# Second expert layer of a fused two-layer model: expert results stored in sorted order and gathered by token

## The chip, the cores and the metric

One NeuronCore of one Trainium2 chip. The metric is the device time of one execution in microseconds (us): the median of several runs for the kernel, and one profiled execution for the trace. PE is TensorE, DVE is VectorE, ACT is ScalarE, POOL is GpSimd, SP is SyncE.

## The reference

The model runs two layers over 16 sequences of 256 tokens of width 128 (4096 tokens). Layer 0 is a Mamba-2 block with a small memory, then a top-1 mixture of experts. Layer 1 is 16-head attention, then a top-2 mixture of experts with a shared expert. Every block is followed by a residual add and a layer norm. The change touches the last block alone:

```python
scores_aE = x_aD @ router_DE                                  # 4096 tokens, 8 experts
topv_aK, topi_aK = jax.lax.top_k(scores_aE, 2)
gates_Ea = sigmoid(masked_aE).T                               # 0 where an expert was not chosen
routed_in_EaD = x_aD[None] * gates_Ea[:, :, None]
h_EaF = silu(einsum(routed_in, w_in_eDF)) * einsum(routed_in, w_swiglu_eDF)
out_EaD = einsum('eaf,efd->ead', h_EaF, w_out_eFD)
out = shared(x) + sum over the experts of out_EaD
x = layernorm(x + out)
```

## The kernel before, in words

The tokens lie on chip as `X`, 32 groups of 128 (`NT`). The function `experts` is called once for each layer, with `choices` = 1 for layer 0 and 2 for layer 1. It does not multiply every token by every expert. Each token's row, scaled by its gate, is **sent** to a place in DRAM that groups rows by expert (`sorted`); each expert's rows are padded to whole tiles of 128, and `USED` = 39 tiles hold all rows of a choice whatever the routing. The place of each token is in `k.POS[:, c, n]`, computed on DVE. Layer 1 has 2 x 39 = 78 tiles (`tiles`), the first choice's 39 and then the second's.

- SP (L1074 to L1097) loads tile g into `XG[:, g % 8]` (L1077) once tile g-8 has been copied out of its slot (`s_xc`).
- PE turns the tile (L1374), multiplies it by its expert's gate and up weights (L1381) and, two tiles later, by the down weights (L1389). It runs ahead of DVE by `AHEAD` = 2 and behind by `BEHIND` = 2 tiles.
- ACT copies weights (L1310) and applies silu (L1316).
- DVE copies the turned tile (L1230) and the token numbers that travel in column 128 of each row into `ID` (L1229), multiplies (L1235) and copies the results to `OG`, which is `ZS[0]` (L1243). `OG` has `RING` = 32 slots.
- POOL sends the rows (`send`, L1103; 32 indirect DMAs for each choice, one per group of 128 tokens) and then, for each tile, scatters the 128 result rows to the places of their tokens in DRAM tensor `by_token` (`give`, L1109; one indirect DMA for each of the 78 tiles).

The way back to the chip: once all 39 tiles of the first choice are scattered, SP loads them as plain rows, two DMAs of 1 MB (L1082), in the middle of the second choice's tile loads. DVE adds them to `ACC` in eight pieces (`first_choice`, L1248), one beside each of the last eight tiles. After the last scatter has landed SP loads the second choice's rows in five groups (`TAIL`, of 8, 8, 8, 4 and 4 token groups; L1088). For each group DVE adds (L1269) and takes the layer-norm statistics (L1272, L1278), POOL computes the inverse root (`rstd`, L1115 and L1119), ACT (and DVE for half of the last group, L1284) normalises (L1328), and SP stores the output (L1096). POOL executes its instructions in the order in which they are written: sends, scatters, `rstd`.

Of the kernel before, what the change touches and what calls it, by code (L numbers as in the profile page):

```python
# [8 lines left out]
ALU = mybir.AluOpType  # L9
# [3 lines left out]
P = 128  # L13
B, T, D = 16, 256, 128
NT = B * T // P
# [14 lines left out]
U32 = mybir.dt.uint32  # L30
# [51 lines left out]
def alone(engine):  # L82

    engine.nop(nofuse=True)
# [901 lines left out]
FLOW = 8  # L986
RING = NT
GROUPS = NT // FLOW
KEPT_W = 4
AHEAD, BEHIND = 2, 2  # L990
USED = (B * T - P) // P + NE
TAIL = [(0, 8), (8, 8), (16, 8), (24, 4), (28, 4)]
PARTS = 2 * UNITS
# [4 lines left out]
def experts(nc, sb, ps, sem, dram, k, layer, choices):  # L998
# [5 lines left out]
    W1, WD, X, ACC = k.W1, k.WD, k.X, k.ACC  # L1004
    XF = k.XF if layer == 0 else k.X
    xs, ys = dram["sorted"][layer:layer + choices], dram["by_token"]
    ZS = [sb(f"ZS{c}", [P, NT, D + 1]) for c in range(choices)]
    OG = ZS[0]
    ID = sb("ID", [P, choices * TILES], U32)
    XG = sb("XG", [P, FLOW, D + 1])  # L1010
    XGT = sb("XGT", [P, FLOW, P])
# [19 lines left out]
    flow, last_c = TILES // FLOW, choices - 1  # L1031
    tiles = choices * USED
    chunks = NT // 4

    s_gu, s_si, s_h, s_dn, s_acc = (sem(f"shared_{n}") for n in ("gate_up", "silu", "h", "down", "accumulated"))
# [4 lines left out]
    s_in = [sem(f"rows_sorted{c}") for c in range(choices)]  # L1040
    s_ld = [sem(f"rows_in{p}") for p in range(FLOW)]
    s_xt, s_xc, e_gu, e_si, e_h, e_dn, s_og, s_wc = (sem(n) for n in (
        "rows_turned", "rows_kept", "e_gate_up", "e_silu", "e_h", "e_down", "e_out", "weights_kept"))
    s_st = [sem(f"row_slot_out{r}") for r in range(RING)]
    s_sum = sem("first_choice_added")
    s_first, s_y = sem("first_choice_back"), [sem(f"group_back{g}") for g in range(len(TAIL))]
# [3 lines left out]
    def bank(p, a=0, z=512):  # L1050
        return ps[:, p * 512 + a:p * 512 + z]

    def outs(tiles, slot):

        return len([g for g in range(tiles) if g % RING == slot])

    def rows4(t, n):
        return t[:, 4 * n:4 * n + 4, 0:D]
# [4 lines left out]
    def counts(c, a=0, z=512):  # L1063
        return ps[:, 3072 + 512 * c + a:3072 + 512 * c + z]

    with nc.Block(no_gpsimd_drain=True) as block:
        @block.sync
        def _(sp):
            if layer == 0:
                load_projections(sp, dram, k)  # L1070
            for c in range(choices):
                sp.wait_ge(s_in[c], 16 * NT)
                for i in range(USED):
                    g = c * USED + i  # L1074
                    if g >= FLOW:
                        sp.wait_ge(s_xc, g - FLOW + 1)
                    sp.dma_start(XG[:, g % FLOW], xs[c][i * P:i * P + P, :]).then_inc(s_ld[g % FLOW], 16)  # L1077
                    if c and i == USED - FLOW:
                        for r in range(RING):
                            sp.wait_ge(s_st[r], 16 * outs(USED, r))  # L1080
                        for h in range(2):
                            sp.dma_start(ZS[1][:, 16 * h:16 * h + 16, 0:D],  # L1082
                                         ys[0][2048 * h:2048 * h + 2048, :].rearrange("(n p) d -> p n d", p=P)
                                         ).then_inc(s_first, 16)
            for r in range(RING):
                sp.wait_ge(s_st[r], 16 * outs(tiles, r))
            for g, (a, n) in enumerate(TAIL):
                sp.dma_start(OG[:, a:a + n, 0:D],  # L1088
                             ys[last_c][P * a:P * a + P * n, :].rearrange("(n p) d -> p n d", p=P)).then_inc(s_y[g], 16)
            if layer == 1:  # L1090
                out = dram["out"].rearrange("b (t p) d -> p (b t) d", p=P)
                for g, (a, n) in enumerate(TAIL):
                    sp.wait_ge(s_x, g + 1)
                    if g == len(TAIL) - 1:
                        sp.wait_ge(s_xd, 1)
                    sp.dma_start(out[:, a:a + n, :], X[:, a:a + n, :]).then_inc(k.s_out, 16)  # L1096
                sp.wait_ge(k.s_out, 16 * len(TAIL))  # L1097

        @block.gpsimd
        def _(pool):  # L1100
            def send(c, n):
                pool.wait_ge(s_z[c], n // 4 + 1)
                nc.gpsimd.indirect_dma_start(out=xs[c], out_offset=bass.IndirectOffsetOnAxis(ap=k.POS[:, c, n:n + 1], axis=0),  # L1103
                                             in_=ZS[c][:, n], in_offset=None).then_inc(s_in[c], 16)

            def give(c, i):
                g = c * USED + i
                pool.wait_ge(s_og, g + 1)
                nc.gpsimd.indirect_dma_start(out=ys[c], out_offset=bass.IndirectOffsetOnAxis(ap=ID[:, g:g + 1], axis=0),  # L1109
                                             in_=OG[:, g % RING, 0:D], in_offset=None).then_inc(s_st[g % RING], 16)  # L1110

            def rstd(g, n):
                p = g % SLOTS
                pool.wait_ge(s_var, g + 1)
                nc.gpsimd.tensor_tensor(MV[:, p, 0:n, 1], MV[:, p, 0:n, 1], k.POWER[:, 0:n], ALU.pow).then_inc(s_plink, 1)  # L1115
                pool.wait_ge(s_plink, g + 1)
                if g >= SLOTS:
                    pool.wait_ge(s_x, g - SLOTS + 1)
                nc.gpsimd.tensor_tensor(NB[:, p, 0:n], NM[:, p, 0:n], MV[:, p, 0:n, 1], ALU.mult).then_inc(s_nb, 1)  # L1119

            for c in range(choices):
                pool.wait_ge(s_pos, c + 1)
                for n in range(NT):
                    send(c, n)
            for c in range(choices):
                for i in range(USED):
                    give(c, i)
            for g, (_, n) in enumerate(TAIL):
                rstd(g, n)

        @block.vector
        def _(dve):
# [93 lines left out]
            def rows_kept(g):  # L1226
                p = g % FLOW
                dve.wait_ge(s_xt, g + 1)
                nc.vector.tensor_copy(ID[:, g:g + 1], XG[:].bitcast(U32)[:, p, D:D + 1])  # L1229
                nc.vector.tensor_copy(XGT[:, p], bank(p, 0, P)).then_inc(s_xc, 1)  # L1230

            def products(g):
# [4 lines left out]
            def out_rows(g):  # L1237
# [3 lines left out]
                else:  # L1241
                    dve.wait_ge(s_st[g % RING], 16 * (g // RING))
                nc.vector.tensor_copy(OG[:, g % RING, 0:D], bank(g % FLOW, 2 * P, 3 * P)).then_inc(s_og, 1)  # L1243

            def first_choice(n):
                if n == 0:
                    dve.wait_ge(s_first, 32)
                nc.vector.tensor_tensor(rows4(ACC, n), rows4(ACC, n), rows4(ZS[1], n), ALU.add).then_inc(s_sum, 1)  # L1248

            for g in range(AHEAD):  # L1250
                rows_kept(g)
# [12 lines left out]
            link = Links(dve, s_link)  # L1264
            for g, (a, n) in enumerate(TAIL):
                p = g % SLOTS
                dve.wait_ge(s_y[g], 16)
                for h in range(a // 4, (a + n) // 4):
                    last = nc.vector.tensor_tensor(rows4(ACC, h), rows4(ACC, h), rows4(OG, h), ALU.add)  # L1269
                link(last)  # L1270
                for t in range(n):
                    last = nc.vector.bn_stats(BN[:, p, t], ACC[:, a + t, :])  # L1272
                link(last)
                if g >= SLOTS:
                    dve.wait_ge(s_x, g - SLOTS + 1)
                alone(dve)
                for t in range(n):
                    last = nc.vector.bn_aggr(MV[:, p, t], BN[:, p, t])  # L1278
                link(last)
                nc.vector.tensor_scalar(NM[:, p, 0:n], MV[:, p, 0:n, 0], -1.0, None, ALU.mult)  # L1280
                nc.vector.tensor_scalar(MV[:, p, 0:n, 1], MV[:, p, 0:n, 1], EPS, None, ALU.add).then_inc(s_var, 1)
            dve.wait_ge(s_plink, len(TAIL))
            for t in range(n // 2, n):
                last = nc.vector.tensor_scalar(X[:, a + t, :], ACC[:, a + t, :], MV[:, p, t, 0:1], MV[:, p, t, 1:2],  # L1284
                                               ALU.subtract, ALU.mult)
# [140 lines left out]
def load_projections(sp, dram, k):  # L1426

    sp.dma_start(k.c("earlier"), dram["wqkv"]).then_inc(k.s_qkv, 16)
    sp.dma_start(k.c("later"), dram["qscale"]).then_inc(k.s_qkv, 16)
    sp.dma_start(k.c("slot")[:, 0:3], dram["bqk"]).then_inc(k.s_qkv, 16)  # L1430
# [809 lines left out]
```

## Time and profile before

| | us |
|---|---|
| median of 3 runs | 1065.31 (1064.55 to 1069.82) |
| the profiled execution, its time | 1064.26 |
| its span, first to last instruction | 1062.4 |
| the 78 tiles of layer 1, on PE | 905 to 1023 |
| the rest of layer 1's experts, after the last tile | 1023 to 1062.4 |

The page shows PE busy 83% of the span, DVE 67%, ACT 48% and POOL 45%. The share of a whole span says little here, as the program is a chain of stages. What is read below is the last stage alone: who is busy in it, and which wait ends last. Starts are in microseconds from the start of the span.

### The profile page before, as it was taken

The page shows a single profiled execution, that of the slowest core. Times are in us where ns is not written, and L with a number is a line of the kernel's source. Part 1 is how long each engine was busy: PE and PEld are TensorE (multiplying, and loading weights), DVE is VectorE, ACT ScalarE, POOL GpSimd, SP SyncE. Part 2 cuts the span into 40 slices and gives each one's busy share as a digit, 9 for nine tenths or more (in the row PEclk, how much of TensorE's full clock was granted, in tenths as well). Part 3 has the DMA queues.
Part 4 walks back from the last instruction along what each step waited for, and adds up shares of the span by engine and source line. Part 5 has one row for each costly group of instructions (what it writes and reads, how often), then busy time and mean ns, then how long its engine had stood idle before and what let it go on. Part 6 is the DMA issues. An engine that isn't in the chain of part 4 may idle for free. (4 is left out here: it accounts for less than half of the span.)

```text
span 1062.4 us, 25235 instructions
## 1 busy us (share of the span) xinstructions
PE 878.1 (83%) x8753; PEld 718.8 (68%) x8753; DVE 714.3 (67%) x1936; ACT 507.1 (48%) x1055; POOL 480.2 (45%) x668
## 2 busy tenths in 40 slices
PE   6699999999986988991668888888886987999940
PEld 5578788888864878991445555555554877999940
DVE  6478889888974664565587777777751356566546
ACT  3344554445531212662636666666664211666524
POOL 4020122112221156564574666676521077777763
PEclk9999999999985589996778999999998688999975
DMA  8420000000000012323672233223100012333515
GB/s 304 175 126 1 0 0 0 0 0 0 0 0 1 13 35 60 91 77 94 161 128 45 48 58 58 50 52 63 34 4 1 0 49 73 96 99 100 172 49 155
DMA packets 65130, 65.75 MB, mean 62 GB/s; under 512 B 12448, under 2 KB 57632, under 8 KB 63984
## 3 DMA queue, kind: packets, MB, share of 16 engines
q1 hardware_dynamic: 52080, 44.13, 15.8%
q0 software_dynamic: 12960, 20.37, 7.2%
q8 instruction: 61, 1.00, 0.4%
q14 instruction: 29, 0.24, 0.1%
HBM read 27.41 MB, written 24.03 MB: 48 GB/s over the span
## 5 line engine op out<-in xcount | busy, mean ns | idle before, releaser
L1762 DVE TENSOR_REDUCE attention_MXA<-ps 128x4 f32<-128x1024 f32 x128 | 154.9, 1223 | 47.4 <-PE ps L1914 47.1
L1829 ACT ACTIVATE XNT<-ps 128x512 f32<-128x512 f32 x256 | 140.6, 596 | 77.6 <-PE ps L1917 76.3
L1109 POOL DMA_INDIRECT by_token<-experts_ZS,experts_ID x117 | 113.0, 965 | 51.9 <-DVE experts_ZS L1243 33.0
L1103 POOL DMA_INDIRECT sorted<-experts_ZS,POS x96 | 94.4, 984 | 91.2 <-DVE POS L1181 62.5
L1381 PE MATMUL ps<-experts_XGT,experts_WC 128*128 128x128 f32 x936 | 125.2, 278 | 0.2 <-DVE experts_XGT L1230 0.2
L1593 POOL DMA_DIRECT2D ROWS<-QK x192 | 108.1, 566 | 35.0 <-issue 10.2
L1381 PEld LDWEIGHTS ps<-experts_XGT,experts_WC 128*128 128x128 f32 x936 | 115.3, 194 | 0.5 <-DVE experts_XGT L1230 0.5
L1905 PE MATMUL ps<-ROWS 50*128 50x256 bf16 x512 | 105.3, 286 | 12.3 <-DMA ROWS<-QK 8.6
L1909 PE MATMUL ps<-ROWS 53*128 53x256 bf16 x512 | 101.3, 276 | 0.7 <-ACT XNT L1829 0.5
L1914 PE MATMUL ps<-SI,DL 64*128 64x64 bf16 x1024 | 97.4, 195 | 0.0
L1917 PE MATMUL ps<-SI,DL 64*128 64x64 bf16 x1024 | 93.7, 190 | 0.0
L1914 PEld LDWEIGHTS ps<-SI,DL 64*128 64x128 bf16 x1024 | 86.2, 99 | 5.6
L451 POOL TENSOR_TENSOR mamba_YSQ<-mamba_YSQ 128x256 f32<-128x256 f32 x16 | 11.8, 734 | 164.6 <-ACT mamba_YSQ L679 164.6
L1917 PEld LDWEIGHTS ps<-SI,DL 64*128 64x128 bf16 x1024 | 83.2, 96 | 3.2
L1943 PE MATMUL ps<-XNT,attention_VSA 128*9 128x256 f32 x1024 | 68.3, 385 | 18.2 <-DVE attention_YAA L1770 16.9
L1905 PEld LDWEIGHTS ps<-ROWS 50*128 50x128 bf16 x512 | 47.6, 95 | 48.4 <-issue 17.3
L1316 ACT ACTIVATE experts_SG<-ps 128x256 f32<-128x256 f32 x117 | 44.8, 383 | 67.5 <-PE ps L1381 65.8
L1243 DVE COPY experts_ZS<-ps 128x128 f32<-128x128 f32 x117 | 34.2, 292 | 62.2 <-PE ps L1389 59.7
L1310 ACT ACTIVATE experts_WC<-W 128x512 f32 x117 | 72.3, 622 | 5.0 <-issue 4.5
L1389 PE MATMUL ps<-WD,experts_HG 128*128 x468 | 71.3, 276 | 1.1 <-DVE experts_HG L1235 1.1
L1341 PE MATMUL ps<-XNT,W 128*128 128x256 f32 x256 | 70.6, 426 | 1.3 <-PEq L924 1.3
L1389 PEld LDWEIGHTS ps<-WD,experts_HG 128*128 128x128 f32 x468 | 61.5, 192 | 1.5 <-issue 1.5
(295 smaller groups left out, 2190.1 us busy)
## 6 DMA issues: line engine op xcount, KB each, us to landing
sorted<-Z SPq DMA_DIRECT2D x3, 2580.0 KB, 13.5
experts_XG<-sorted SPq DMA_DIRECT2D x117, 64.5 KB
ROWS<-QK SPq DMA_DIRECT2D x192, 32.0 KB
ROWS<-QK POOLq DMA_DIRECT2D x192, 32.0 KB, 8.2
W<-w SPq DMA_DIRECT2D x2, 2304.0 KB, 15.6
experts_ZS<-by_token SPq DMA_DIRECT2D x6, 512.0 KB, 5.5
WD<-wd SPq DMA_DIRECT2D x2, 1152.0 KB, 19.8
X<-x SPq DMA_DIRECT2D x4, 512.0 KB, 5.6
```

What stands on the lines that cost most here:

```text
L1103: nc.gpsimd.indirect_dma_start(out=xs[c], out_offset=bass.IndirectOffsetOnAxis(ap=k.POS[:, c, n:n + 1], axis=0), in_=ZS[c][:, n], in_offse ...
L1109: nc.gpsimd.indirect_dma_start(out=ys[c], out_offset=bass.IndirectOffsetOnAxis(ap=ID[:, g:g + 1], axis=0), in_=OG[:, g % RING, 0:D], in_of ...
L1310: nc.scalar.activation(WC[:, g % KEPT_W], W1[:, bass.ds(one, 1), :].rearrange("p a f -> p (a f)"), ACT.Copy).then_inc(s_wc, 1)
L1381: last = nc.tensor.matmul(bank(p, i * P, i * P + P), WC[:, g % KEPT_W, i * P:i * P + P], XGT[:, p], start=True, stop=True)
L1389: last = nc.tensor.matmul(bank(p, 2 * P, 3 * P), HG[:, p, f * P:f * P + P], WD[:, bass.ds(one, 1), f].rearrange("p a f -> p (a f)"), start ...
L1593: engine.dma_start(k.RW[r:r + AD, i, p, :, at], k.QK[64 * hh:64 * hh + 64, i, PAIRS[c][i], cols]).then_inc(s, 16)
L1762: nc.vector.tensor_reduce(MX[:, p].rearrange("p t (b a) -> p b t a", b=2)[:, :, :, m], ps[:, 1024 * (m % 2):1024 * (m % 2) + 1024].rearran ...
L1829: nc.scalar.activation(PR[:, h // 4 % 2, other % 4], bank(1, h), ACT.Exp, scale=BASE[other % 2]).then_inc(s_ex, 1)
L1905: nc.tensor.matmul(o1, k.RW[r1, 0, p1, i1 // 2, x1 * T + t * P:x1 * T + t * P + P], k.RW[r1, 1, p1, i1 // 2, x1 * T:x1 * T + T], start=Tru ...
L1909: nc.tensor.matmul(o2, k.RW[r2, 1, p2, h2 // 2, x2 * T + t * P:x2 * T + t * P + P], k.RW[r2, 0, p2, h2 // 2, x2 * T:x2 * T + T], start=Tru ...
L1914: last1 = nc.tensor.matmul(o1[:, at:at + HROWS], k.DL[d1, 0, m], k.SI[d1, i1 // 2], start=False, stop=(m == 1))
L1917: last2 = nc.tensor.matmul(o2[:, at:at + HROWS], k.DL[d2, 1, m], k.SI[d2, h2 // 2], start=False, stop=(m == 1))
```

## The change

In layer 1 alone (`gathers`), results are no longer scattered. SP stores each tile of `OG` as it is, in sorted order, with a plain DMA (`stored`), 13 tiles behind its loads (`STORE_BEHIND`) and the last 13 and one more after them. POOL fetches the rows by token: 32 indirect gathers for the first choice, addressed by `k.POS`, into `ZS[1]` when the first 39 stores have landed, and 32 for the second choice into `BACK` (the memory of `k.XNT`, free by then) when all stores have landed. SP's loads of `by_token` are gone in layer 1, and so is the `ID` copy on DVE. `rstd` stays behind the gathers in POOL's program. Layer 0 is as it was.

```diff
+STORE_BEHIND = FLOW + AHEAD + BEHIND + 1
...
+    gathers = layer == 1
+    BACK = k.XNT[:].rearrange("p (n d) -> p n d", d=D) if gathers else OG
...
+    def stored(sp, g):
+        sp.wait_ge(s_og, g + 1)
+        i = g % USED
+        sp.dma_start(ys[g // USED][i * P:i * P + P, :], OG[:, g % RING, 0:D]).then_inc(s_st[g % RING], 16)
...
-                    if c and i == USED - FLOW:
-                        for r in range(RING):
-                            sp.wait_ge(s_st[r], 16 * outs(USED, r))
-                        for h in range(2):
-                            sp.dma_start(ZS[1][:, 16 * h:16 * h + 16, 0:D],
-                                         ys[0][2048 * h:2048 * h + 2048, :].rearrange("(n p) d -> p n d", p=P)
-                                         ).then_inc(s_first, 16)
...
+                    if gathers and g >= STORE_BEHIND:
+                        stored(sp, g - STORE_BEHIND)
+            if gathers:
+                for g in range(tiles - STORE_BEHIND, tiles):
+                    stored(sp, g)
+            else:
+                for r in range(RING):
+                    sp.wait_ge(s_st[r], 16 * outs(tiles, r))
+                for g, (a, n) in enumerate(TAIL):
+                    sp.dma_start(OG[:, a:a + n, 0:D],
+                                 ys[last_c][P * a:P * a + P * n, :].rearrange("(n p) d -> p n d", p=P)).then_inc(s_y[g], 16)
...
-            for c in range(choices):
+            def take(c, n, out, signal):
+                nc.gpsimd.indirect_dma_start(out=out, out_offset=None, in_=ys[c][0:USED * P, :],
+                                             in_offset=bass.IndirectOffsetOnAxis(ap=k.POS[:, c, n:n + 1], axis=0)
+                                             ).then_inc(signal, 16)
+
+            if gathers:
+                pool.wait_ge(s_in[1], 16 * NT)
+                for r in range(RING):
+                    pool.wait_ge(s_st[r], 16 * outs(USED, r))
+                for n in range(NT):
+                    take(0, n, ZS[1][:, n, 0:D], s_first)
+                pool.wait_ge(s_gu, PARTS)
+                for r in range(RING):
+                    pool.wait_ge(s_st[r], 16 * outs(tiles, r))
+                for g, (a, n) in enumerate(TAIL):
+                    for t in range(a, a + n):
+                        take(1, t, BACK[:, t], s_y[g])
+            else:
                 for i in range(USED):
-                    give(c, i)
+                    give(0, i)
...
-                nc.vector.tensor_copy(ID[:, g:g + 1], XG[:].bitcast(U32)[:, p, D:D + 1])
+                if not gathers:
+                    nc.vector.tensor_copy(ID[:, g:g + 1], XG[:].bitcast(U32)[:, p, D:D + 1])
...
-                    dve.wait_ge(s_first, 32)
+                    dve.wait_ge(s_first, 16 * NT)
...
-                dve.wait_ge(s_y[g], 16)
+                dve.wait_ge(s_y[g], 16 * n if gathers else 16)
...
-                    last = nc.vector.tensor_tensor(rows4(ACC, h), rows4(ACC, h), rows4(OG, h), ALU.add)
+                    last = nc.vector.tensor_tensor(rows4(ACC, h), rows4(ACC, h), rows4(BACK, h), ALU.add)
```

POOL's program in layer 1's experts, before (line, kind, out<-in, shape, count of equal rows; the first and the last rows of `rstd` close the piece):

```order
L1103 DMA sorted<-experts_ZS,POS 5120x129 x64
L1109 DMA by_token<-experts_ZS,experts_ID 9216x128 x78
L1115 TENSOR_TENSOR experts_MV<-experts_MV,POWER 128x8
L1119 TENSOR_TENSOR experts_NB<-experts_NM,experts_MV 128x8
...
L1115 TENSOR_TENSOR experts_MV<-experts_MV,POWER 128x4
L1119 TENSOR_TENSOR experts_NB<-experts_NM,experts_MV 128x4
```

The same place in the changed program (its line numbers are its own; L1110 is the send, L1122 and L1126 are `rstd`):

```order
L1110 DMA sorted<-experts_ZS,POS 5120x129 x64
L1133 DMA experts_ZS<-by_token,POS 128x128 x32
L1133 DMA XNT<-by_token,POS 128x128 x32
L1122 TENSOR_TENSOR experts_MV<-experts_MV,POWER 128x8
L1126 TENSOR_TENSOR experts_NB<-experts_NM,experts_MV 128x8
```

78 scatters, each of which could go as its tile was done, have become two closed runs of 32 gathers, and `rstd` stands behind both.

SP's program in the same stage, before (loads of tiles, the first choice's way back, the last seven loads, the second choice's way back, the output):

```order
L1077 DMA experts_XG<-sorted 128x129 x71
L1082 DMA experts_ZS<-by_token 128x16x128 x2
L1077 DMA experts_XG<-sorted 128x129 x7
L1088 DMA experts_ZS<-by_token 128x8x128 x3
L1088 DMA experts_ZS<-by_token 128x4x128 x2
```

And in the changed program (L1085 is the load of a tile, L1072 the store of one):

```order
L1085 DMA experts_XG<-sorted 128x129 x14
L1072 DMA by_token<-experts_ZS 128x128
L1085 DMA experts_XG<-sorted 128x129
...
L1072 DMA by_token<-experts_ZS 128x128 x14
L1103 DMA out<-X 128x8x128 x3
```

From the fifteenth tile on, a store stands between every two loads; the two large loads in the middle and the five at the end are gone.

## Rows read from the trace of the kernel before

**Rows 1.** Busy time of each engine in five stretches of the last stage.
```profile
core 0: us, PE busy (x) PEld busy (x) DVE busy (x) ACT busy (x) POOL busy (x), PEclk, DMA share, GB/s
...
950.00:995.00 45.00, 45.00 (x406) 45.00 (x405) 27.37 (x126) 28.47 (x63) 34.02 (x37) 1.00 0.35 99
...
1023.00:1038.00 15.00, 0.00 (x0) 0.00 (x0) 0.00 (x0) 0.00 (x0) 6.70 (x7) 0.57 0.29 85
```
**Rows 2.** The chain that ended last, 998 to 1040: start, us, what.
```profile
998.75 9.10 DMA experts_XG<-sorted
...
1022.68 0.30 DVE experts_ZS L1243
...
1030.84 2.23 DMA by_token<-experts_ZS,experts_ID
1033.85 4.19 DMA experts_ZS<-by_token
...
1038.13 1.30 DVE ACC L1269 x2
```
**Rows 3.** Line 1109, the scatters of both layers: durations in ns, landings.
```profile
L1109 POOL DMA_INDIRECT by_token<-experts_ZS,experts_ID x117: 954/958/1150, 429.6 to 1030.8; - x117
...
DMA to landing us min/median/max: 2.2/2.3/6.6
```
**Rows 4.** POOL in order of time, some of the 78 scatters of layer 1.
```profile
932.70 0.96 POOL L1109 DMA_INDIRECT by_token<-experts_ZS,experts_ID  x1 [0.30 <-DVE experts_ZS L1243]
...
1016.58 1.14 POOL L1109 DMA_INDIRECT by_token<-experts_ZS,experts_ID  x1 [0.30 <-issue]
...
1029.57 0.96 POOL L1109 DMA_INDIRECT by_token<-experts_ZS,experts_ID  x1 [0.30 <-issue]
1030.84 0.96 POOL L1109 DMA_INDIRECT by_token<-experts_ZS,experts_ID  x1 [0.30 <-issue]
```
**Rows 5.** Line 1103, the sends.
```profile
L1103 POOL DMA_INDIRECT sorted<-experts_ZS,POS x96: 954/958/1437, 378.8 to 931.4; - x96
```
**Rows 6.** Line 1593 on POOL, plain DMAs of the attention stage.
```profile
L1593 POOL DMA_DIRECT2D ROWS<-QK x192: 561/561/703, 524.2 to 754.4; - x192
```
**Rows 7.** Line 1077, SP's loads of tiles, 900 to 1063.
```profile
L1077 SPq DMA_DIRECT2D experts_XG<-sorted x70: 319/320/4016, 906.9 to 1005.5; - x70
```
**Rows 8.** DVE in order of time, result copies of tiles 38 and 39 and the first late tile.
```profile
965.66 0.29 DVE L1243 COPY experts_ZS<-ps 128x128 f32<-128x128 f32 x1 [0.57 <-PE ps L1389]
...
967.11 0.29 DVE L1243 COPY experts_ZS<-ps 128x128 f32<-128x128 f32 x1 [0.57 <-PE ps L1389]
...
1005.39 0.28 DVE L1230 COPY experts_XGT<-ps 128x128 f32<-128x128 f32 x1
...
1008.34 0.28 DVE L1230 COPY experts_XGT<-ps 128x128 f32<-128x128 f32 x1
...
1010.41 0.68 DVE L1248 TENSOR_TENSOR ACC<-ACC,experts_ZS 128x512 f32<-128x512 f32 x1
```
**Rows 9.** DMA issues by line, 1040 to 1063: KB, us to landing.
```profile
out<-X SPq DMA_DIRECT2D x3, 512.0 KB, 3.2
out<-X SPq DMA_DIRECT2D x2, 256.0 KB, 2.4
```
**Rows 10.** All engines in order of time, the tail after the scatters.
```profile
1041.21 0.64 DVE L1278 BATCH_NORM_AGGREGATE experts_MV<-experts_BN 128x2 f32<-128x6 f32 x8
...
1042.22 2.04 POOL L1115 TENSOR_TENSOR experts_MV<-experts_MV,POWER 128x8 f32<-128x8 f32 x1 [10.43 <-DVE experts_MV L1281]
...
1044.58 3.18 ACT L1328 ACTIVATE X<-ACC,experts_NB,experts_MV 128x128 f32<-128x128 f32 x8 [23.66 <-POOL experts_NB L1119]
...
1050.05 2.01 POOL L1115 TENSOR_TENSOR experts_MV<-experts_MV,POWER 128x8 f32<-128x8 f32 x1 [1.64 <-DVE experts_MV L1281]
...
1055.66 0.38 DVE L1278 BATCH_NORM_AGGREGATE experts_MV<-experts_BN 128x2 f32<-128x6 f32 x4 [1.78 <-ACT X L1328]
```

More of the change, by code:

```diff
@@ L1077, in _ @@
                     sp.dma_start(XG[:, g % FLOW], xs[c][i * P:i * P + P, :]).then_inc(s_ld[g % FLOW], 16)
-                    if c and i == USED - FLOW:
-                        for r in range(RING):
-                            sp.wait_ge(s_st[r], 16 * outs(USED, r))
-                        for h in range(2):
-                            sp.dma_start(ZS[1][:, 16 * h:16 * h + 16, 0:D],
-                                         ys[0][2048 * h:2048 * h + 2048, :].rearrange("(n p) d -> p n d", p=P)
-                                         ).then_inc(s_first, 16)
[L1085 to L1089, printed above, removed]
+                    if gathers and g >= STORE_BEHIND:
[9 more added lines that the diff above has]
+                                 ys[last_c][P * a:P * a + P * n, :].rearrange("(n p) d -> p n d", p=P)).then_inc(s_y[g], 16)
             if layer == 1:
```

## The prediction, made before the changed kernel was run

> **What bounds the kernel now.** I read first the busy times by stretch, to see which stage the change can move. From 950 to 995 PE is busy 45.00 of 45.00 us at the full granted clock (1.00, which is 2.4 GHz), while POOL is busy 34.02 us [rows 1]: the 78 tiles of the second layer run at PE's pace. That pace is the distance of two result copies, 967.11 - 965.66 = 1.45 us a tile [rows 8]. From 1023 to 1038 no compute engine does anything and POOL issues 7 more scatters [rows 1].
>
> Second, the chain of waits at the end. The last result copy is at 1022.68 and ends at 1022.98. Scatters still follow, as POOL came late to them; the last is issued at 1030.84 and lands 2.23 us later, at 1033.07. SP's load starts at 1033.85, and DVE gets its first group at 1038.13 [rows 2]. So 15.2 us pass between the last result and the first add, and 8.2 of them are scatters that POOL had not got to. Why POOL was late is in its order of time: its first scatter starts at 932.70 because 64 sends stand before it, and from there all 78 follow each other at 0.96 busy and 0.30 between, (1030.84 - 932.70) / 77 = 1.275 us each on average [rows 4], with a median of 958 ns busy [rows 3]. One with nothing beside it takes 1030.84 - 1029.57 = 1.27 us from start to start; a few beside DVE's adds at L1248 are at 1.14 busy [rows 4]. I use 1.265.
>
> Third, an idle time inside the tiles: one tile load of SP is on the chain with 9.10 us [rows 2], and one of SP's issues took 4016 ns where the median is 320 [rows 7]. It stands right behind the two 1 MB loads. PE runs out of tiles: two copies of turned tiles are 1008.34 - 1005.39 = 2.95 us apart, 1.50 more than the pace [rows 8].
>
> **The change, part by part.**
>
> *Stores by SP.* SP issues two DMAs a tile, a load at 0.32 [rows 7] and a store. A store of 128 rows of 512 bytes is like the load, so 0.64 of each 1.45 us: hidden by PE's pace. If it cost 1.13 or more, SP would become the pace; no row is near that. The wait ahead of store g-13 is for a copy that DVE does ahead of the one that releases load g, so it never holds a load. Cost: nothing.
>
> *The ID copy* (DVE) and the scatters during the tiles go. DVE is busy 27.37 of 45 us and waits for PE before each result copy [rows 1, 8]. Gain: nothing, PE covers it.
>
> *The two 1 MB loads* go, and with them the 1.50 us of PE idle. Gain 1.5.
>
> *The first 32 gathers.* The result of tile 38 is copied by 965.66 + 0.29 = 965.95 [rows 8]. SP's store lands after some 2.1 us (a scatter of the same size takes 2.3 [rows 3]; the 256 KB store 2.4 and the 512 KB one 3.2 [rows 9], which continued downward gives 1.8). Then POOL steps over waits that are already met: SP took 1033.85 - 1033.07 = 0.78 us for 18 of these [rows 2], so 1.1 us for 25. POOL starts at about 969.1. No gather is in the trace. The nearest row is the scatter, the same kind of instruction with the same 128 rows: 1.265 us. From below there is POOL's plain DMA at 0.56 [rows 6], from above the longest send, 1.44 busy and 0.30 between, 1.74 [rows 5]. I take the scatter's, since both build 128 row addresses from 128 indices. The last of the 32 is issued at 969.1 + 31 x 1.265 = 1008.3 and lands 2.3 later at 1010.6. DVE needs it at the first add, at 1010.41 before [rows 8], now 1.5 earlier: 1008.9. DVE waits 1.7 us, with rows_kept and products of the next tiles queued behind that wait; PE has about one tile of work in hand, so it loses between 0 and 1.7. I take 1.0. The last result copy then ends at 1022.98 - 1.5 + 1.0 = 1022.5.
>
> *The second 32 gathers.* None may start before the last store has landed: 1022.5 + 2.1 + 0.8 (18 waits) = 1025.4. They take 32 x 1.265 = 40.5 us and nothing covers them but DVE's adds and statistics of the groups as they come. That is the heart of the change: 8.2 us of late scatters, 5.1 us of loads' waiting and flight (1038.13 - 1033.07) are replaced by 40.5 us of issue on one engine. Beside DVE's adds of two on-chip tiles (L1248) scatters took 1.14 instead of 0.96 [rows 4]; with eight such adds in the tail, between 0 and 1.5 us more, I take 1.0. All gathers are issued at 1066.9.
>
> The Trainium skill (SBUF — State Buffer, section Who interferes with whom) says that a DVE instruction with two SBUF inputs contends with a GpSimd instruction that reads SBUF, and that the later one blocks fully. The trace agrees in sign, with 1.14 against 0.96. Full blocking would give up to eight adds of 0.68, 5.4 us, in place of 1.0, and a time of about 1093.
>
> *rstd behind the gathers.* POOL executes in order, so the first inverse root waits for the last gather's issue, though its statistics are ready 25 us earlier (eight gathers, a landing, and the 4.1 us from DVE's first add to the first root in rows 2 and 10, 1025.4 + 10.1 + 2.3 + 4.1 = 1041.9). Before, the tail from the first inverse root to the end of the span was 1062.4 - 1042.22 = 20.2 us. Now the second group is ready too, so ACT normalises two groups back to back. I walk it from the first root at T with the steps of rows 10: 2.4 us from a root to ACT's start, 3.2 for ACT's eight, 1.0 from an aggregate to its root. ACT ends group 0 at T + 5.6 and group 1 at T + 8.8; DVE's third aggregate, released by the first, reaches POOL at T + 6.6, ACT starts group 2 at T + 9.0 and ends it at T + 12.2. That releases the last aggregate at T + 12.3; before it was at 1055.66, 6.7 us from the end [rows 10]. So the tail is 19.0 us, 1.2 less.
>
> **Sum.** 1066.9 + 19.0 = 1085.9 for the span against 1062.4, or +23.5 us. The profiled execution took 1064.26, so 1087.8 for its like; the median of the runs is 1065.31, 1.05 above it, which gives 1088.8. I say **1089**.
>
> **The rivals.** A measurement of this kernel tells 0.5%, 5.3 us, from no change.
>
> *A gather dearer than a scatter* (chance 0.17). At 1.5 us both runs of gathers grow: the first by 7.3, which DVE and then PE wait out in full, the second by 7.5: about 1104. For it: a gather reads DRAM and writes the chip, and no row shows one. Against it: sends and scatters, with different widths and targets, both have 958 ns [rows 3, 5], so the price seems to hang on the count of rows.
>
> *A gather somewhat cheaper* (0.11): if the 0.30 between falls away, 0.96 each, the second run takes 30.7, the first comes in time: 1.0, 9.8 us less and the same tail, about 1078.
>
> *No change* (0.05): a gather costs POOL what its plain DMA does, 0.56 [rows 6]: 1025.4 + 17.9 + 19.0 = 1062.3 for the span, 1065.
>
> *Faster* (0.03): the work of a gather is not on POOL's queue; POOL only hands it on, as SP does in 0.32 [rows 7]. The decisive point is 0.40 us a gather: (1062.4 - 5.3 - 19.0 - 1025.4) / 32. At 0.32 the run takes 10.2 us, DVE's statistics of group 0 are the later ones, at 1025.4 + 8 x 0.32 + 2.3 + 4.1 = 1034.4, the roots start at 1035.7, and the end is near 1054.7, or a time of 1057.6. Against it stand 213 indirect DMAs of this trace, none under 954 ns [rows 3, 5]. The Trainium skill (DMA: Bandwidth & Descriptors, section Anatomy of one DMA) would favour this: it calls descriptor generation small, and says that many descriptors can be emitted before the incremental cost shows. The rows of this case speak against it: 958 ns of POOL for each 128 rows.
>
> *The first choice's return stalls the tiles much more than I say* is part of the dearer gather, as both come from the same price.
>
> **How the numbers follow.** The forecast, a gather like a scatter with my bounds for the stall, the contention and the landing (1085 to 1093), has 0.64. With the two rivals beside it, at 1078 and 1104, the range 1077 to 1104 holds a little over 0.8. Faster 0.03, same 0.05, slower 0.92.
>
> **What would show it.** In the changed profile: (1) 64 POOL indirect gathers with a mean busy time near 0.96 and 1.26 apart; (2) PE idle in the tiles near 1008 of about 1 us, behind DVE's first add waiting for gathers, and no large SP issue; (3) SP's loads and stores at 0.32, never waited for; (4) the last gathers issued at about 1066, more than 40 us after the last matmul, with DVE's first add of the tail near 1038; (5) the first inverse root directly behind the last gather, and 19 us from it to the end. The prediction is wrong if a gather costs POOL under 0.6 or over 1.6 us, or if stores hold the loads and PE idles all through the tiles.

## The result, and the profile after

| | before | changed |
|---|---|---|
| median of 4 runs each, us | 1064.93 (1062.08 to 1069.82) | 1086.61 (1084.63 to 1088.51) |
| ratio | | 1.0201, 95% interval 1.0183 to 1.0219 |
| the profiled execution, its time | 1064.26 | 1088.21 |
| its span | 1062.4 | 1086.4 |

The changed kernel is 2.0% slower, 21.7 us between the medians. The first thing to read is again the busy time by stretch.

```profile
core 0: us, PE busy (x) PEld busy (x) DVE busy (x) ACT busy (x) POOL busy (x), PEclk, DMA share, GB/s
...
950.00:995.00 45.00, 45.00 (x406) 45.00 (x405) 25.42 (x93) 28.47 (x63) 17.62 (x19) 1.00 0.45 119
...
1023.00:1065.00 42.00, 0.89 (x6) 0.52 (x4) 11.43 (x53) 0.00 (x0) 28.02 (x30) 0.55 0.19 52
```

In the tiles nothing that matters changed: PE is still busy 45.00 of 45.00 us, and POOL, which had 34.02 us of work there [rows 1], has 17.62. In the 42 us behind the tiles PE and ACT do nearly nothing, DVE is busy 11.43, and POOL issues 30 DMAs one after the other. Next, the two runs of gathers: durations in ns, first and last start, landings.

```profile
L1133 POOL DMA_INDIRECT experts_ZS<-by_token,POS x32: 940/944/999, 971.9 to 1010.7; - x32
L1133 POOL DMA_INDIRECT XNT<-by_token,POS x32: 940/944/986, 1028.1 to 1066.9; - x32
...
DMA to landing us min/median/max: 2.4/2.5/3.0
```

And POOL in order of time. These rows answer to [rows 4] and to the roots of [rows 10].

```profile
971.89 1.00 POOL L1133 DMA_INDIRECT experts_ZS<-by_token,POS  x1 [37.48 <-DMA by_token<-experts_ZS]
...
1028.14 0.94 POOL L1133 DMA_INDIRECT XNT<-by_token,POS  x1 [16.54 <-issue]
...
1065.63 0.94 POOL L1133 DMA_INDIRECT XNT<-by_token,POS  x1 [0.30 <-issue]
1066.88 0.94 POOL L1133 DMA_INDIRECT XNT<-by_token,POS  x1 [0.30 <-issue]
1067.85 1.68 POOL L1122 TENSOR_TENSOR experts_MV<-experts_MV,POWER 128x8 f32<-128x8 f32 x1
...
1074.12 2.01 POOL L1122 TENSOR_TENSOR experts_MV<-experts_MV,POWER 128x8 f32<-128x8 f32 x1 [2.43 <-DVE experts_MV L1306]
```

A gather keeps POOL busy for 944 ns, with 0.30 to the next: (1066.88 - 1028.14) / 31 = 1.250 us from start to start. The first root starts right behind the last gather. DVE in order of time answers to [rows 8] and to the first add in [rows 2]:

```profile
1010.18 0.28 DVE L1255 COPY experts_XGT<-ps 128x128 f32<-128x128 f32 x1
1013.14 0.69 DVE L1273 TENSOR_TENSOR ACC<-ACC,experts_ZS 128x512 f32<-128x512 f32 x1 [2.68 <-DMA experts_ZS<-by_token,POS]
...
1024.44 0.29 DVE L1268 COPY experts_ZS<-ps 128x128 f32<-128x128 f32 x1 [0.94 <-PE ps L1414]
1039.49 1.29 DVE L1294 TENSOR_TENSOR ACC<-ACC,XNT 128x512 f32<-128x512 f32 x2 [14.76 <-DMA XNT<-by_token,POS]
...
1073.12 0.64 DVE L1303 BATCH_NORM_AGGREGATE experts_MV<-experts_BN 128x2 f32<-128x6 f32 x8 [10.73 <-ACT X L1353]
```

DVE waits 2.68 us for the first choice's gathers at 1013.14. Of this PE feels one idle time, in its order of time:

```profile
1014.70 0.71 PE L1414 MATMUL ps<-WD,experts_HG 128*128 x4 [1.19 <-DVE experts_HG L1260]
```

Last, SP's loads (L1085, both layers) and stores (L1072), answering to [rows 7], with the landing of the stores.

```profile
L1085 SPq DMA_DIRECT2D experts_XG<-sorted x117: 319/320/1591, 420.9 to 1006.1; - x117
```
```profile
L1072 SPq DMA_DIRECT2D by_token<-experts_ZS x78: 319/430/1423, 913.8 to 1024.8; - x78
...
DMA to landing us min/median/max: 1.5/2.1/3.9
```

Where the 24.0 us between the two spans lie, cut at four events that both traces have:

| | before | changed | difference |
|---|---|---|---|
| start to the first result copy of layer 1 | 910.59 | 912.55 | +1.96 |
| from there to the end of the last result copy | 112.39 | 112.18 | -0.21 |
| from there to the first inverse root | 19.24 | 43.12 | +23.88 |
| from there to the end of the span | 20.18 | 18.55 | -1.63 |

The first line is work that the change does not touch. In the traces of the experiments below that start lies between 907.1 and 912.4, so it moves from run to run. The other three lines are the change: +22.0 us, in these two traces. Added to the median before this is 1087.0, and the median measured is 1086.61. I call the last three lines together **the stage**: 151.8 us before, 173.9 now. The experiments are compared by it, as it leaves the drift of the start out.

### The profile page after: what moved, and what is told of

Its sections match the earlier page's. It is cut to its first block and busy times, and to the rows that moved or that the text cites. A ratio compares the mean times of both kernels' runs of the same rounds, so it can differ in the third digit from the quotient of the medians.

```text
span 1086.4 us, 25212 instructions
## 1 busy us (share of the span) xinstructions
PE 879.0 (81%) x8753; PEld 718.8 (66%) x8753; DVE 709.6 (65%) x1858; ACT 507.2 (47%) x1055; POOL 464.9 (43%) x654
## 5 line engine op out<-in xcount | busy, mean ns | idle before, releaser
L1110 POOL DMA_INDIRECT sorted<-experts_ZS,POS x96 | 95.1, 991 | 90.7 <-DVE POS L1205 62.1
L1325 ACT ACTIVATE experts_SS<-ps 128x512 f32<-128x512 f32 x32 | 19.1, 597 | 88.2 <-PE ps L1366 88.2
```

## The experiments

The theory of the prediction: the second choice's 32 gathers start behind the last store, POOL hands out one each 1.25 us whatever the transfer does, and the roots stand behind them. Its rivals, tried in turn: the time is in the first choice's half, in the stall of the tiles, in the position of the roots, in the landing or the traffic of the rows. And one question goes to the reason that I gave for the price: does it hang on the count of rows? All edits are to the changed kernel except the last. Where a diff shows `...`, lines that only follow from those printed are left out: semaphores, waits, loads, the copy of `ID`. Times of the kernel before, run beside them, are 1064.19, 1065.02 and 1066.21.

**1. Which half costs: the first choice alone.** The second choice is scattered and loaded as before.

```diff
...
-                for g, (a, n) in enumerate(TAIL):
-                    for t in range(a, a + n):
-                        take(1, t, BACK[:, t], s_y[g])
+                for i in range(USED):
+                    give(1, i)
...
```

Expected: 

> One part alone: the first choice is stored and gathered as in the change, the second is scattered and loaded as before. Theory (the end is set by POOL's queue, 1.25 us for every indirect DMA of 128 rows): the gathers end near 1011, the 39 scatters behind them take 39 x 1.265 = 49.3 us to 1061, landing, waits and load 7.4 more, then the old tail of 24.3: a span near 1093, a time near 1093. Rival 1 (the first choice's gathers are free, being covered by tiles, and all of the loss is the second choice's): no slower than before, 1065. Rival 2 (what slows is DVE's wait in the tiles): as the change without its tail, about 1067. Scatters run beside DVE's adds here and SP has no 1 MB loads then: if they stay at 0.96 us, the 1.14 us of before came from those loads, if they show 1.14, from the adds.

Measured: 1092.82 us, ratio 1.0267 (1.0249 to 1.0284), stage 180.2. It is slower than the whole change. POOL in order of time shows it, with the end of the gathers, the first scatters and the last of the 39:

```profile
1009.24 0.95 POOL L1140 DMA_INDIRECT experts_ZS<-by_token,POS  x1 [0.30 <-issue]
1010.49 1.00 POOL L1123 DMA_INDIRECT by_token<-experts_ZS,experts_ID  x1 [0.31 <-issue]
...
1013.08 0.96 POOL L1123 DMA_INDIRECT by_token<-experts_ZS,experts_ID  x1 [0.30 <-DVE experts_ZS L1270]
...
1058.62 0.96 POOL L1123 DMA_INDIRECT by_token<-experts_ZS,experts_ID  x1 [0.30 <-issue]
```

The gathers of the first choice hold POOL from the end of tile 38 to 1010, so no scatter of the second choice may go before most of its tiles are done; 39 of them then follow each other, (1058.62 - 1010.49) / 38 = 1.267 us from start to start. The time is POOL's queue behind the last tile, whatever kind of DMA stands in it. None of these scatters took 1.14 us. By the expectation that would lay the long scatters of before on the two large loads; run 10 and the last section show that it does not.

**2. The second choice alone.** The first choice is scattered and loaded in two DMAs of 1 MB as before.

```diff
...
-                for n in range(NT):
-                    take(0, n, ZS[1][:, n, 0:D], s_first)
+                for i in range(USED):
+                    give(0, i)
...
```

Expected: 

> The other part alone: the first choice is scattered and loaded as before, the second stored and gathered. Theory: the last result copy stays within 1 us of both kernels' (PE idles 1.5 us behind the 1 MB loads in place of 1.4 us behind DVE's wait), and 32 gathers and the tail follow it as in the change: same time as the change, 1087 within 2. Rival 2 (the stall of the first choice's return in the tiles matters): several us faster than the change. The gathers' run should again be 40 us.

Measured: 1087.41 us, ratio 1.0218 (1.0200 to 1.0236), stage 173.4 against 173.9. The second choice's half is nearly the whole loss. The first choice's half isn't free, but its parts nearly cancel: without its gathers the tiles take 110.3 us from the first to the last result copy where the changed kernel's take 111.9, but the second choice's gathers start 0.5 us later after the last copy (3.9 against 3.4) and the tail is 0.6 longer (19.1 against 18.55). No trace gives a cause for these two. Against what I had expected of the large loads, the stall of 1.50 us before [rows 8] did not come with them: the turned copies at 1008 are 1.59 apart and not 2.95.

```profile
1008.01 0.28 DVE L1269 COPY experts_XGT<-ps 128x128 f32<-128x128 f32 x1
...
1009.60 0.28 DVE L1269 COPY experts_XGT<-ps 128x128 f32<-128x128 f32 x1
```

**3. The stall of the tiles.** DVE's eight adds of the first choice are moved behind the last tile, where DVE has time.

```diff
-                if choices > 1 and tiles - chunks <= i < tiles:
-                    first_choice(i - tiles + chunks)
             if choices > 1:
+                for n in range(chunks):
+                    first_choice(n)
```

Expected: 

> The changed kernel with DVE's eight adds of the first choice behind the last tile's result copy, where DVE idles 14.8 us, instead of beside the last eight tiles. Theory: PE's idle of 1.4 us at 1013 goes, the last result copy comes 1.5 us earlier, and so does the end: 1085. Rival (the wait is absorbed by PE's work in hand and costs nothing): 1086.6, no difference.

Measured: 1084.25 us, ratio 1.0188 (1.0171 to 1.0205), stage 172.3. From the first to the last result copy 110.17 us pass instead of 111.89: the wait at 1013.14 and the adds together cost the tiles 1.7 us in the changed kernel. Nearly all of it is the wait: run 2, with the adds beside its tiles but no first gathers to wait for, has 110.31.

**4. The price of a gather by its rows.** Half of each of the second choice's gathers is left out.

```diff
-                        take(1, t, BACK[:, t], s_y[g])
+                        nc.gpsimd.indirect_dma_start(out=BACK[0:64, t], out_offset=None, in_=ys[1][0:USED * P, :],
+                                                     in_offset=bass.IndirectOffsetOnAxis(ap=k.POS[0:64, 1, t:t + 1], axis=0)
+                                                     ).then_inc(s_y[g], 16)
```

Expected: 

> The second choice's 32 gathers fetch the rows of partitions 0 to 63 alone (the other half of the result is left out). Theory (POOL pays for each row, 128 rows in 0.94 us): a gather is busy 0.47 to 0.6 us, 0.77 to 0.9 from start to start, the run is 11 to 15 us shorter, about 1073 to 1076. Rival (a fixed price for each indirect DMA): 0.94 busy as before, 1087.

Measured, in two executions: 1085.95 us, ratio 1.0193 (1.0163 to 1.0222), stage 172.4. The line of the halved gathers:

```profile
L1148 POOL DMA_INDIRECT XNT<-by_token,POS x32: 893/901/912, 1028.0 to 1065.3; - x32
```

Half of the rows save 944 - 901 = 43 ns, and 32 of these are 1.4 us of the 1.5 by which the stage is shorter. My reason for the price falls: it is paid for each instruction, hardly for each row.

**5. What makes an indirect DMA dear.** The same 32 transfers of 128 rows by POOL, but plain; rows come in sorted order, so the ordering by token is left out.

```diff
-                        take(1, t, BACK[:, t], s_y[g])
+                        nc.gpsimd.dma_start(BACK[:, t], ys[1][P * t:P * t + P, :]).then_inc(s_y[g], 16)
```

Expected: 

> In place of the second choice's 32 gathers POOL issues 32 plain DMAs of 128 rows in sorted order (the ordering by token is left out). It tells what the index costs. If the price is per row, plain or not: 0.9 to 1.1 us each, the run 5 to 11 us shorter at most. Rival (it is the reading of indices that costs): 0.56 us as POOL's plain DMAs of the attention stage, the run 22 us shorter, 1065.

Measured: 1063.08 us, ratio 0.9981 (0.9967 to 0.9995), stage 151.4, 22.5 less than the changed kernel's. The rows of POOL: the line by durations, and the run in order of time.

```profile
L1148 POOL DMA_DIRECT2D XNT<-by_token x32: 544/547/597, 1024.5 to 1041.2; - x32
```
```profile
1024.49 17.26 POOL L1148 DMA_DIRECT2D XNT<-by_token  x32 [16.35 <-issue]
1041.77 1.69 POOL L1122 TENSOR_TENSOR experts_MV<-experts_MV,POWER 128x8 f32<-128x8 f32 x1
```

Plain, they stand 17.26 / 32 = 0.54 us apart with no gap between. The indices add 1.25 - 0.54 = 0.71 us to each DMA, 22.7 for the 32, which is as much as the change loses. That the two agree is chance: the loss is the 40.0 us of the run less what the old way back took, and that had indirect DMAs of its own. The gain of 0.2% is no version of this kernel, since the rows are not those of the tokens.

**6. The second choice without POOL's DMAs.** SP loads the second choice in five plain DMAs; here too the ordering by token is left out.

```diff
-                for g, (a, n) in enumerate(TAIL):
-                    for t in range(a, a + n):
-                        take(1, t, BACK[:, t], s_y[g])
...
+                for g, (a, n) in enumerate(TAIL):
+                    sp.dma_start(BACK[:, a:a + n], ys[1][P * a:P * a + P * n, :].rearrange("(n p) d -> p n d", p=P)
+                                 ).then_inc(s_y[g], 16)
...
```

Expected: 

> In place of the second choice's 32 gathers SP loads the five groups as plain rows in sorted order (the ordering by token is left out). Theory (the 40 us are POOL's issue and not the DMA engines, the stores or the waits): DVE's first add comes 7 us after the last result copy, the tail is the old one of 24.3 us, the time is near 1056. Rival (the flight of rows that were just stored is what takes long): the adds stay far apart, over 1070.

Measured, in two executions: 1056.61 us, ratio 0.9917 (0.9886 to 0.9948), stage 142.9. DVE's last result copy, and its first add:

```profile
1022.44 0.29 DVE L1268 COPY experts_ZS<-ps 128x128 f32<-128x128 f32 x1 [0.84 <-PE ps L1414]
1029.36 1.29 DVE L1294 TENSOR_TENSOR ACC<-ACC,XNT 128x512 f32<-128x512 f32 x2 [6.63 <-DMA XNT<-by_token]
```

The stores and the way back over DRAM take 6.6 us. So of the changed kernel's stage, 173.9 - 142.9 = 31.0 us are POOL's hand-outs and not traffic or landings: 32.4 less up to the first root, and 1.6 more in the tail, where no two groups are ready together. The path of storing is sound; the price is in ordering by 32 indirect DMAs.

**7. Half as many gathers.** Every other gather of the second choice is left out.

```diff
-                    for t in range(a, a + n):
+                    for t in range(a, a + n, 2):
...
-                dve.wait_ge(s_y[g], 16 * n if gathers else 16)
+                dve.wait_ge(s_y[g], 8 * n if gathers else 16)
```

Expected: 

> Only every other of the second choice's 32 gathers is issued (half of its rows are left out). Theory: the run of gathers halves, 16 x 1.25 = 20.0 us less, and the tail behind it stays 18.6: 1067. Rival (DVE's statistics or the landings set the pace of the tail): under 12 us less.

Measured: 1066.39 us, ratio 1.0010 (0.9993 to 1.0027), stage 153.9. That is 20.0 less for 16 gathers, 1.25 us each. Together with run 4: the rows halved give 1.5 us, the instructions halved give 20.0.

**8. The roots' place.** The roots of the first two groups are put between the gathers, after those of the next group.

```diff
                         take(1, t, BACK[:, t], s_y[g])
+                    if g in (1, 2):
+                        rstd(g - 1, TAIL[g - 1][1])
...
```

Expected: 

> The changed kernel with the inverse roots of groups 0 and 1 issued by POOL between the gathers, behind those of group 1 and of group 2, instead of behind all. Theory (in-order POOL holds statistics that are ready): the gathers end 4.4 us later, but ACT's first two groups (6.3 us) and DVE's third aggregate are done by then, the last three roots follow at 1074.6 to 1077.4, the end is near 1083 in the trace, 3 us less. Rival (the tail is bound by the last group alone, so that the roots only delay the gathers): 4 us slower, 1091.

Measured: 1086.06 us, ratio 1.0210 (1.0193 to 1.0227), stage 172.5. The stage is 1.4 us shorter, half of what I had expected; the medians differ by 0.6, which is within their spread. POOL around the first moved root, and DVE at the adds beside it and at the last aggregate:

```profile
1046.46 1.68 POOL L1122 TENSOR_TENSOR experts_MV<-experts_MV,POWER 128x8 f32<-128x8 f32 x1
1048.22 0.55 POOL L1126 TENSOR_TENSOR experts_NB<-experts_NM,experts_MV 128x8 f32<-128x8 f32 x1
1048.93 1.27 POOL L1133 DMA_INDIRECT XNT<-by_token,POS  x1 [0.17 <-issue]
```
```profile
1048.01 1.30 DVE L1297 TENSOR_TENSOR ACC<-ACC,XNT 128x512 f32<-128x512 f32 x2 [5.93 <-DMA XNT<-by_token,POS]
...
1077.16 0.38 DVE L1306 BATCH_NORM_AGGREGATE experts_MV<-experts_BN 128x2 f32<-128x6 f32 x4 [2.46 <-ACT X L1356]
```

What is behind the last gather gets shorter, from 1086.4 - 1066.88 = 19.5 us to 1083.9 - 1070.62 = 13.3. But the row of gathers, from 1026.8 to 1070.6, has grown by 5.1 us to 43.8: each root takes its own time, and now DVE's adds of the next group (here from 1048.01 to 1049.31) fall on the product and the gather behind it, which take 0.55 and 1.27 instead of 0.20 and 0.94. And the last aggregate waits for ACT to leave the slot that group 2 holds. The roots are a small part of the loss.

**9. Both reorderings, 3 and 8 together**, as the best case for the change.

Expected: 

> Both changes to the order in the changed kernel together: adds behind the last tile, two roots between the gathers. Theory: the gains add, as they lie in different stretches of the same chain: late_adds measured 1084.3 and roots_between 1086.1 against 1086.6, so 1083.8, still 19 us over the kernel before, since the run of 32 gathers stays at 40 us. Rival (reordering can hide the gathers): under 1075.

Measured: 1083.80 us, ratio 1.0166 (1.0145 to 1.0187), stage 170.8. The two gains in the stage, 1.6 and 1.4, add up: 3.1 us. Each of these three rests on one trace. It is still slower than the kernel before, as 32 x 1.25 us remain.

**10. The kernel before, with its adds late.** The edit of run 3, made to the kernel before. It asks whether DVE's adds had made the scatters of 1.14 us, and whether a shorter stretch of tiles would help there.

Expected: 

> The kernel before with DVE's eight adds of the first choice moved behind the last tile's result copy. Theory A (an add of two on-chip tiles that is under way when an indirect DMA starts holds back that DMA's reading of its indices): the five scatters of 1.11 to 1.15 us near 1012 to 1018 become 0.96 and POOL's queue ends 0.9 us earlier; the tiles may end 1.5 us earlier or later, which matters to nobody, as POOL's queue sets the end. The time is 1 us less or the same within 0.3%: 1063 to 1065. Rival B (something else, such as the large loads, lengthened those scatters): they stay at 1.14. Rival C (the tiles set the end of the kernel before, not POOL's queue): 2 us or more less.

Measured: 1065.14 us against 1066.21, ratio 0.9996 (0.9984 to 1.0008), stage 151.3 against 151.8. POOL in order of time, in the same place and beside DVE's block of adds, and that block:

```profile
1013.71 0.96 POOL L1109 DMA_INDIRECT by_token<-experts_ZS,experts_ID  x1 [0.30 <-issue]
...
1025.09 1.35 POOL L1109 DMA_INDIRECT by_token<-experts_ZS,experts_ID  x1 [0.30 <-issue]
1026.74 0.96 POOL L1109 DMA_INDIRECT by_token<-experts_ZS,experts_ID  x1 [0.31 <-issue]
```
```profile
1024.33 5.00 DVE L1248 TENSOR_TENSOR ACC<-ACC,experts_ZS 128x512 f32<-128x512 f32 x8
```

The scatters of 1.11 to 1.15 are gone, and one of 1.35 has come. The adds had cost POOL 5 x 0.18 = 0.9 us and now cost 0.4, which is the 0.5 us by which the stage is shorter. The tiles took as long as before, 112.3 us to the end of the last copy against 112.4, so it is POOL's queue that ended earlier: before the change too, it set the end, not the tiles.

## Why the prediction was right, and where its steps missed

The forecast was 1089 with a range of 1077 to 1104; 1086.61 lies in the likeliest case, and the mechanism that it named is the one found: 8.2 us of late scatters and 5.1 of loading gave way to 32 gathers that nothing covers. Step by step:

- **The price of a gather**: 1.265 us forecast, 1.250 measured, 40.0 instead of 40.5 for the run. The number held but its reason did not. "Both build 128 row addresses from 128 indices" made the rows the cost; run 4 shows 43 ns for 64 rows. What scatter, send and gather share is that each is one indirect instruction. Had the change halved the rows of each and doubled the count, my reason would have forecast no difference, and by the prices of run 4 it would nearly have doubled the run of gathers: 64 x 1.20 = 77 us, an estimate.
- **The start of the second gathers**: 2.9 us after the last copy forecast, 1028.14 - 1024.73 = 3.41 measured. It was 3.99 instead of 3.15 for the first choice. There 0.92 is a step that the prediction lacks: tile 38 was copied by 967.91, and SP issued its store only behind the next load.

```profile
968.83 0.43 SPq L1072 DMA_DIRECT2D by_token<-experts_ZS  x1
```

  It landed 1.76 later, and POOL began 1.30 after that, where I had 1.1. For the second choice SP issued at once, and the steps over the waits and the start were put too short: POOL stepped over the last waits until 1027.44 and began its gather 0.70 later. I had scaled SP's steps and not POOL's.
- **Contention with DVE's adds**: +1.0 forecast, about 0.05 measured (in the second run one gather of 986 ns, at 1040.62; the median is 944). I took each add to cost a scatter 0.18, when in the rows only a DMA that starts well inside an add is longer. In the tail each group's first add starts within 0.12 us of a gather (1039.49 and 1039.37, 1049.39 and 1049.40), and its second has at most 0.2 us left when the next gather comes. And only six of the eight adds ran beside gathers; the last two, at 1073.95 and 1076.76, came behind the last one. For the same reason the dearer form that I had weighed, full blocking with 5.4 us in all, never came up: no gather began with more than 0.17 us of an add left, but for those that began together with one.
- **The two large loads and the stall in the tiles**: I gave a gain of 1.5 for the loads and a loss of 1.0 for the new wait, 0.5 in all; the trace has 0.2. That it came so near is luck, as both terms were too small: against the 110.5 us that run 3 needs to the end of the last copy, with neither the stall nor the wait, the tiles of before took 1.9 longer and those of the changed kernel 1.7. DVE waited 2.68 and not 1.7: the first gathers started 0.8 later and landed in 2.5 instead of 2.3, DVE was ready for them 0.4 earlier, and their row was 0.5 shorter. That the loads cause the stall of before is not shown: run 10 has both (PE waits 1.7 us there for a tile, as before), but run 2 has the loads and not the stall.
- **SP's stores at nothing**: right for PE, which never waited for a load in layer 1, but not for the first gathers, as said. Their issue takes 430 ns, not the load's 320.
- **The roots behind the gathers**: a tail of 19.0 forecast, 18.55 measured. The way was right: ACT takes two groups in one run of 16, and DVE's aggregate of group 2 waits for it (10.73 us in the row of 1073.12). In run 8 the place of the roots is worth 1.4 us of the stage.
- **The rivals**: the rival of no change gave a gather the price of a plain DMA. Run 5 gives about the time worked out for it, 1063 against 1065, but for DMAs without indices. What spoke against it were the 213 indirect DMAs of the trace before, none under 954 ns, and that was the right evidence. By the Trainium skill (DMA: Bandwidth & Descriptors, section Anatomy of one DMA) many descriptors come before their incremental cost shows; on rows the traces agree, with 43 ns for 64. What decided here is another part of the price, the 0.94 us for which an indirect DMA of 128 rows holds POOL, and still 0.90 with half the rows.

The misses are of both signs, and that they cancel to 1.5 us is in part luck. The row of gathers with its contention took 39.7 us up to the root and not 41.5, and the tail 0.45 less; the start took 0.5 more and the tiles 0.3. Together the stage grew by 22.0 us where 23.5 was forecast. Of the 2.4 us between 1089 and 1086.61 that is 1.5; 0.4 is the median of before, 1064.93 in this comparison; 0.2 is the rounding of 1088.8 to 1089; the last 0.3 has no cause that the traces name.

## What to carry to other kernels

Two orders that move the same bytes differ by when the expensive instruction may be issued: a scatter goes as its tile is done and hides beside the next, a gather that may read any row must wait for all of them. So count the instructions that an ordering places behind its last input, and multiply by the price of one on its queue, taken from the nearest rows of the trace (1.25 us here, where the whole way through DRAM took 6.6). To make such a run shorter, look for fewer instructions before fewer rows: half the instructions saved 20.0 us here, half the rows in each 1.5.

## What the runs showed of the hardware

- **An indirect DMA on POOL is paid by the instruction.** 944 ns with 128 rows, 901 with 64, and 0.30 between two of them; a plain one of 128 rows 547 ns with nothing between, and one of attention's [rows 6] 561. Whether a single one with more than 128 indices would cost more was not tried.
- **An add of DVE holds back an indirect DMA of POOL, by the order in which they start.** Before, the add ran from 1013.30 to 1013.98 and the scatter that started at 1013.67, with 0.3 us of the add left, took 1.14. In run 1 the scatter of 1013.08 started 0.15 before the add, at 1013.23, and took 0.96:

```profile
1013.23 0.67 DVE L1275 TENSOR_TENSOR ACC<-ACC,experts_ZS 128x512 f32<-128x512 f32 x1
```

  The wait follows what is left of the add when the DMA starts, less about 0.13 us:

  | indirect DMA | left of the add | longer than the median by |
  |---|---|---|
  | 1026.74, run 10 | 0.07 | 0.00 |
  | 1040.62, changed kernel | 0.17 | 0.04 |
  | 1013.67, before | 0.31 | 0.18 |
  | 1025.09, run 10 | 0.52 | 0.39 |

  One that starts together with an add doesn't wait: the gather of 1049.40, 0.01 behind the add's start, took 0.94. POOL's plain DMAs don't wait either. In run 5 two started with 0.28 and 0.34 us of an add left, at 1031.00 and 1031.54, and took 0.54 and 0.55, the median. So what waits is in the part that the indices add.

```profile
1030.59 1.29 DVE L1294 TENSOR_TENSOR ACC<-ACC,XNT 128x512 f32<-128x512 f32 x2 [9.33 <-DMA XNT<-by_token]
1031.54 0.55 POOL L1148 DMA_DIRECT2D XNT<-by_token  x1
```

  POOL's own small product of two tiles, 0.20 us alone, took 0.55 beside DVE's adds in run 8. This is the form that the Trainium skill gives it (SBUF — State Buffer, section Who interferes with whom): a DVE instruction with two SBUF inputs contends with a GpSimd one that reads SBUF, and issue order decides who waits. The traces agree, with a wait of 0.04 to 0.39 us for one meeting. That it is the reading of the indices from SBUF that waits fits both, but no run shows it by itself.
